# A transformer layer on one core: FFN weights loaded in pieces, and converted in four portions at the end of attention

## The chip, the cores and the metric

The kernel runs on one NeuronCore of a Trainium2 chip. The metric is the device time of one execution in microseconds (us). The engines are TensorE (PE, with its weight loads as PEld), VectorE (DVE), ScalarE (ACT), GpSimd (POOL) and SyncE (SP), which here issues every DMA. Each engine runs its own instruction list in order; they meet only at semaphores (`wait_ge`, `then_inc`).

## The reference

```python
x = hidden_states                                # (8, 512, 512) float32
x = x + layernorm(attention(layernorm(x)))       # 32 heads of 16 channels, Wq Wk Wv Wo and biases
x = x + layernorm(ffn(layernorm(x)))
# ffn: wq = w.astype(float8_e4m3fn).astype(float32) for gate_w, up_w (512, 1536) and down_w (1536, 512)
#      gate = silu((x @ gate_wq) * gate_scale);  up = (x @ up_wq) * up_scale
#      ((gate * up) @ down_wq) * down_scale
```

All of it is float32; only the FFN weights are rounded to fp8 values.

## The kernel before, in words

There are 8 batches of 512 rows. The kernel has two passes. The attention pass goes through the batches b = 0 to 7 (a "turn" each) and writes the middle rows to DRAM; the FFN pass then reads them back, batch by batch. Both passes are in one program, and the last attention turn (`last`, b = 7) already does the first work of the FFN.

A turn has STEPS = 32 steps n. A step handles one block of 128 keys for a group g = n // 4 of four heads:

- PE makes four score tiles (`scores`, L1058), and beside them four tiles for the row maxima of a later group (`maxima_scores`, L1035, 28 steps' worth of blocks ahead; so they end at step 24), then the product of the previous step's probabilities with v (`contexts`, L1070). In steps that have a side piece it also does part of a projection (`side`, L996).
- ACT turns each score tile into `probs` by Exp (L733). PE's score tiles rotate over three banks, as do the maxima tiles.
- DVE reduces each maxima tile (L827). When a group's 16 maxima are there, PE transposes them (L1047), DVE makes `max_parts` (L843, L845), and SP sends them with two small DMAs into row slots of `q_stack` (`max_rows`, L418), where they serve as the softmax's subtracted maximum. The scores of step 4g wait for them (`m_in`). So group 5's go out in step 17 and are wanted in step 20, group 7's go out in step 25 and are wanted in step 28.
- Every eight steps the denominators of two groups are taken apart (ACT L676, L677; DVE L852, L857, L861), inverted (ACT L685, L687, refined L692) and applied by four POOL multiplications (L530 to L543).

SP's list is in the order of the steps too. A DMA that stands behind another on SP is issued only after it, and all of them go into one queue (q1).

The fp8-rounded weights are made during earlier turns and kept in DRAM as `gate_rounded`, `up_rounded`, `down_rounded` (float16). In step 14 of the last turn the memory of attention's projections is free, and SP issues, one after another: the first FFN rows (`x_rows_ffn`, L476), the gate weights (L478, 1.5 MB), the up weights (L479, 1.5 MB), two scale vectors in 4-byte elements (L481, L482), the down scale spread over the partitions (L483) and the down weights (`down_rounded_in`, L484, 1.5 MB). At step 16 the stacks of group 7 are filled (`fill`, L406 to L412), at step 17 group 5's maxima go out.

DVE converts the down weights from float16 to the float32r tile `down_q`, in 12 blocks of 128x512 (L931), all at the head of step 24, ahead of that step's maxima. In step 26 it takes the statistics of the first FFN rows (`first_rows`), in step 27 it normalises them (L935), and in steps 28 to 31 PE transposes them block by block (L1043), ACT makes the high part (`xT_high_ffn`, L750) and DVE the low part (`xT_low_ffn`, L836). Behind step 31 DVE has the last denominators (L852, L857, L861).

The FFN's first batch starts on PE with `gate_up(0)` to `gate_up(2)` (L1357), of which the third waits for the first `fuse` of DVE (L1314); then come attention's last output blocks (`last_blocks`, L996 into `down_sums`), and `down` (L1371), whose first waits for all 12 converted blocks. On ACT the first Silu (L1246) stands behind the last inversion and an activation table load (L1254).

Of the kernel before, what the change touches and what calls it, by code (L numbers as in the profile page):

```python
# [26 lines left out]
P = 128  # L27
# [96 lines left out]
def attention_pass(nc, ctx, block, ident, x, Wq, bq, Wk, bk, Wv, bv, Wo, bo, ffn_weights, ffn_scales, middle):  # L124
# [12 lines left out]
    KC = H // P  # L137
# [220 lines left out]
    turns.close()  # L358
    ffn = ffn_tiles(nc, ctx, B, S, H, I)
    XS = 1024.0  # L360

    shared = Shared()
    shared.ffn, shared.minus_half, shared.XS = ffn, minus_half, XS
# [5 lines left out]
    def _(sp):  # L369
# [69 lines left out]
        def turn(b, last):  # L439
            for n in range(STEPS):  # L440
                if n % T == 0:
                    later, g = divmod(n // T + SETS - 1, G)
                    if b + later < B:
                        if b * STEPS + n:
                            sp.wait_ge(st_full, GH * (b * STEPS + n))
                        fill(b + later, g)
                if n % T == 1:
                    later, g = divmod(n // T + 1, G)
                    if b + later < B:
                        max_rows(b + later, g)  # L450
                if n == 6 and b:
                    load_residual(b, 0)
                    load_residual(b, 1)
                if n == 23 and b:
                    load_residual(b, 2)
                    load_residual(b, 3)
                    send_rows(b, 0)
                    send_rows(b, 1)
                if n == 27 and b:
                    send_rows(b, 2)  # L460
                    send_rows(b, 3)
                j = job_at(RAW_AT, b, n)
                if j is not None:
                    if j:
                        sp.wait_ge(quant, j)
                    sp.dma_start(w_raw, jobs[j][0]).then_inc(raw_in, 16)
                j = job_at(STORE_AT, b, n)
                if j is not None:
                    sp.wait_ge(quant, j + 1)
                    sp.dma_start(jobs[j][1], w_out).then_inc(quant_out, 16)  # L470
                if n == 14 and last:

                    sp.wait_ge(side_free, side_at[("k", KC - 1), b] + 1)
                    sp.wait_ge(rot_free, rot_at[("x", T - 1), b] + 1)
                    sp.wait_ge(rows_out, T * 16)
                    sp.dma_start(ffn.x_rows[:], middle[1].rearrange("(t p) h -> p t h", p=P)).then_inc(ffn.x_in, 16)  # L476
                    sp.wait_ge(quant_out, len(jobs) * 16)
                    sp.dma_start(ffn.gate_q[:], gate_d.rearrange("(c p) i -> p c i", p=P)).then_inc(ffn.w_in["gate"], 16)  # L478
                    sp.dma_start(ffn.up_q[:], up_d.rearrange("(c p) i -> p c i", p=P)).then_inc(ffn.w_in["up"], 16)  # L479
                    gate_s, up_s, down_s = ffn_scales  # L480
                    sp.dma_start(ffn.gs_in[:], gate_s.rearrange("(f p) -> p f", p=P), allow_slow_non_contiguous=True).then_inc(ffn.s_in, 16)  # L481
                    sp.dma_start(ffn.us_in[:], up_s.rearrange("(f p) -> p f", p=P), allow_slow_non_contiguous=True).then_inc(ffn.s_in, 16)  # L482
                    sp.dma_start(ffn.ds_rows[:], down_s.partition_broadcast(P)).then_inc(ffn.s_in, 16)  # L483
                    sp.dma_start(ffn.down_in[:], down_d.rearrange("(f p) h -> p f h", p=P)).then_inc(ffn.w_in["down"], 16)  # L484
                if n == 18 and b + 2 < B:
                    sp.wait_ge(rot_full, rot_at[("x", T - 1), b + 1] + 1)
                    load_x(b + 2)
# [271 lines left out]
    def _(dve):  # L759
# [161 lines left out]
        def turn(b, last):  # L921
            for n in range(STEPS):

                items = rot_step(b, n)
                before = side_end(b, n - 1)
                if last and n == 26:
                    first_rows()
                if last and n == 24:
                    dve.wait_ge(ffn.w_in["down"], 16)
                    for f in range(ffn.F):  # L930
                        dve.tensor_copy(ffn.down_q[:, f, :], ffn.down_in[:, f, :]).then_inc(ffn.down_ready, 1)  # L931
                if last and n == 27:
                    dve.wait_ge(ffn.ln_rstd["in"], 1)
                    for t in range(T):
                        dve.tensor_scalar(ffn.x_rows[:, t, :], ffn.x_rows[:, t, :], ffn.norms["in"]["mean"][:, t:t + 1],  # L935
                                          ffn.norms["in"]["rstd"][:, t:t + 1], ALU.subtract, ALU.mult).then_inc(ffn.xn_ready, 1)
                for k, (item, of) in enumerate(items):
                    reduce_maxima(of, item)
                    if k == 0 and before:
                        take(before[1], before[0])  # L940
                    if k == 1 and before and before[0][0] == "o":
                        dve.wait_ge(side_free, side_at[before] + 1)
                        stats("out", y, before[0][1])
                    if n in (1, 2) and k in (1, 2) and not last:
                        t = 2 * (n - 1) + k - 1
                        if t == 0:
                            dve.wait_ge(x_in, (b + 2) * 16)
                        stats("in", x_rows, t)
                    if n == 3 and k == 1 and not last:
                        moments("in", b + 1)  # L950
                    if n == 18 and k == 1 and b:
                        moments("out", b - 1)
                    if n % 8 == 0 and n and k == 1:
                        denominators_odd(b, n // 8 - 1)
                    if n % 8 == 0 and n and k == 2:
                        contexts_odd(b, n // 8 - 1)
                    if n % 8 == 1 and n > 1 and k == 0:
                        shuffle(n // 8 - 1)
                j = job_at(MAGIC_AT, b, n)
                if j is not None:  # L960
                    dve.wait_ge(raw_in, (j + 1) * 16)
                    dve.tensor_scalar(w_magic.bitcast(I32), w_raw.bitcast(I32), 0x7F800000, None, ALU.bitwise_and).then_inc(power, 1)  # L962
                    dve.wait_ge(power, j + 1)
                    dve.tensor_scalar(w_magic, w_magic, 2.0 ** -6, 1.5 * 2.0 ** 20, ALU.max, ALU.mult).then_inc(magic, 1)  # L964
# [183 lines left out]
def ffn_pass(nc, ctx, block, shared, ident, middle, out):  # L1148
# [184 lines left out]
    def _(pe):  # L1333
# [10 lines left out]
        def gate_up(b, f, first):  # L1344
            k = b * F + f
            if first and f == 0:
                pe.wait_ge(w_in["gate"], 16)
                pe.wait_ge(w_in["up"], 16)
                pe.wait_ge(shared.rot_free, shared.rot_items)
            elif f == 0:  # L1350
                pe.wait_ge(xTl, b * KC)
            elif f >= 2:
                pe.wait_ge(fused, k - 1)
# [64 lines left out]
```

## Time and profile before

| | us |
|---|---|
| median of 3 runs (lowest, highest) | 1727.8 (1726.58, 1728.24) |
| the profiled execution | 1726.27 |
| its span | 1724.5 |

PE is busy for 92% of the span, DVE 69%, ACT 53%, POOL 35%. Matmul ends are modelled and consecutive ones overlap, so a busy PE need not be at its peak. The chain that ended last lies 63% on PE, 21% on DVE and 7% on ACT. The mean granted clock of TensorE is 0.978 of full speed. In the 40 slices of the page, PE is busy 8 to 9 tenths or more in all but two slices after the first; those two, and a slice in which the granted clock is only 0.6, stand at 1120 to 1165 us: the second half of the last attention turn.

Times in the trace count from the start of the span. Rows of a timeline merge neighbours of one kind (x4): the first number is the start, the second the length of the merged piece; what stands in brackets is how long the engine sat idle before it, and who ended that.

### The profile page before, as it was taken

The numbers are of one execution on the slowest core, as the hardware profiler recorded it, in microseconds if no ns is written. First come the engines' busy times: TensorE is split into PE (matmuls) and PEld (weight loads), VectorE is DVE, ScalarE is ACT, GpSimd is POOL, SyncE is SP. The second block draws the span as 40 slices with busy tenths as digits, with TensorE's granted clock in tenths as the row PEclk, the third lists the DMA queues.
The fourth block names the chain that finished last, engine by engine and source line by source line (L and its number), as shares of the span: only waits on it lengthen the run. The fifth ranks groups of instructions, "written<-read, shape, count | busy, mean of one in ns | idle before, by whom it ended". The sixth has DMA issues, their size and how long they took to land.

```text
span 1724.5 us, 22880 instructions
## 1 busy us (share of the span) xinstructions
PE 1584.0 (92%) x8266; PEld 734.5 (43%) x8266; DVE 1192.2 (69%) x2200; ACT 907.9 (53%) x1624; POOL 600.8 (35%) x504
## 2 busy tenths in 40 slices
PE   4898999999999989999989999979999999999996
PEld 3433433334344333333333433314555555555553
DVE  6688888888878978888888887863354254354343
ACT  3177677666857757757766675663222222222221
POOL 4124343533632642533453362143422222222221
PEclk9799999999999999999999999969999999999998
DMA  3312122221312312212221121420121021021110
GB/s 116 86 50 69 41 58 58 83 58 42 102 32 66 99 38 58 88 50 63 64 82 50 38 84 50 141 77 25 37 74 56 19 74 49 25 73 50 49 49 25
DMA packets 81740, 105.63 MB, mean 61 GB/s; under 512 B 16214, under 2 KB 46934, under 8 KB 81624
## 3 DMA queue, kind: packets, MB, share of 16 engines
q1 hardware_dynamic: 81628, 104.17, 20.2%
q8 instruction: 66, 1.08, 0.3%
q14 instruction: 46, 0.38, 0.1%
HBM read 52.71 MB, written 21.50 MB: 43 GB/s over the span
## 4 chain that ended last, share of the span: by engine, by line
PE 63%; DVE 21%; ACT 7%; issue 5%; DMA 3%; SPq 1%; POOL 1%; POOLq 0%; ACTq 0%; DVEq 0%
PE ring L1357 19%; PE side L996 14%; PE down_sums L1371 10%; DVE maxima L827 9%; PE contexts L1070 8%; PE scores L1058 6%; PE maxima_scores L1035 4%; ACT probs L733 3%; DVE channel_shift_bits L964 1%; DVE channel_shift_bits L962 1%; DVE denominators L852 1%; DVE y L818 1%; DVE ctx_raw L857 1%; DVE qkT L811 1%; ACT qkT L660 1%
## 5 line engine op out<-in xcount | busy, mean ns | idle before, releaser
L827 DVE TENSOR_REDUCE maxima<-maxima_scores 128x1 f32<-128x512 f32 x1024 | 655.5, 680 | 106.1 <-PE maxima_scores L1035 102.3
L733 ACT ACTIVATE probs<-scores 128x512 f32<-128x512 f32 x1024 | 550.2, 602 | 301.4 <-PE scores L1058 300.1
L1035 PE MATMUL maxima_scores<-k_stack,q_stack 64*128 64x512 f16 x1024 | 338.8, 388 | 53.2 <-DVE maxima L827 53.0
L1058 PE MATMUL scores<-q_stack,k_stack 64*128 64x512 f16 x1024 | 326.7, 389 | 19.1 <-ACT probs L733 13.2
L1070 PE MATMUL contexts<-probs,v_one 128*32 128x512 f32 x2048 | 277.5, 614 | 17.7 <-ACT denominators L677 12.8
L1314 DVE SCALAR_TENSOR_TENSOR fuse<-ring,up_scale,gate 128x512 f32<-128x512 f32 x96 | 72.0, 750 | 289.2 <-PE ring L1357 280.5
L1228 POOL TENSOR_TENSOR fuse_low<-fuse,fuse_high 128x512 fp32r<-128x512 f32 x96 | 122.9, 1281 | 381.1 <-ACT fuse_high L1250 381.1
L1058 PEld LDWEIGHTS scores<-q_stack,k_stack 64*128 64x128 f16 x1024 | 67.0, 94 | 338.5 <-ACT probs L733 190.0
L1371 PE MATMUL down_sums<-down_q,fuse_high 128*128 128x512 f32 x384 | 166.7, 434 | 1.8 <-POOL fuse_low L1228 1.0
L1250 ACT CAST fuse_high<-fuse 128x512 fp32r<-128x512 f32 x96 | 59.6, 621 | 203.8 <-DVE fuse L1314 162.8
L1246 ACT ACTIVATE gate<-ring,gate_scale 128x512 f32<-128x512 f32 x96 | 66.0, 687 | 176.7 <-PE ring L1357 176.7
L1371 PE MATMUL down_sums<-down_q,fuse_low 128*128 128x512 f32 x384 | 150.5, 392 | 0.0
L1357 PE MATMUL ring<-xT_high_ffn,gate_q 128*128 128x512 f16 x384 | 146.5, 381 | 1.5 <-DVE fuse L1314 1.3
L1357 PE MATMUL ring<-xT_high_ffn,up_q 128*128 128x512 f16 x384 | 145.5, 379 | 0.0
L1357 PE MATMUL ring<-xT_low_ffn,up_q 128*128 128x512 f16 x384 | 145.5, 379 | 0.0
L1357 PE MATMUL ring<-xT_low_ffn,gate_q 128*128 128x512 f16 x384 | 145.5, 379 | 0.0
L1035 PEld LDWEIGHTS maxima_scores<-k_stack,q_stack 64*128 64x128 f16 x1024 | 71.6, 94 | 120.3 <-DVE maxima L827 115.8
L530 POOL TENSOR_TENSOR denominators<-denominators,reciprocals 128x512 f32<-128x512 f32 x32 | 40.9, 1277 | 231.3 <-ACT reciprocals L687 231.3
L547 POOL TENSOR_TENSOR channel_shift<-channel_shift,channel_shift_bits 128x512 f32<-128x512 f32 x36 | 45.6, 1267 | 170.7 <-DVE channel_shift_bits L964 170.7
L1070 PEld LDWEIGHTS contexts<-probs,v_one 128*32 128x32 f32 x2048 | 41.7, 108 | 112.8 <-issue 101.0
L537 POOL TENSOR_TENSOR denominators<-denominators,reciprocals 128x512 f32<-128x512 f32 x32 | 40.7, 1272 | 137.4 <-ACT denominators L692 81.3
L1371 PEld LDWEIGHTS down_sums<-down_q,fuse_high 128*128 128x128 f32 x384 | 72.3, 188 | 24.0 <-POOL fuse_low L1228 1.4
(196 smaller groups left out, 2431.1 us busy)
## 6 DMA issues: line engine op xcount, KB each, us to landing
q_stack<-qkT SPq DMA_DIRECT2D x192, 64.0 KB, 2.0
k_stack<-qkT SPq DMA_DIRECT2D x192, 64.0 KB, 2.0
x_rows<-in_L_attn_hidden_states SPq DMA_DIRECT2D x8, 1024.0 KB, 5.6
x_residual<-in_L_attn_hidden_states SPq DMA_DIRECT2D x32, 256.0 KB, 2.9
middle_rows<-y SPq DMA_DIRECT2D x32, 256.0 KB, 3.3
x_rows_ffn<-middle_rows SPq DMA_DIRECT2D x8, 1024.0 KB, 5.7
x_residual_ffn<-middle_rows SPq DMA_DIRECT2D x8, 1024.0 KB, 7.9
out_rows<-y_ffn SPq DMA_DIRECT2D x32, 256.0 KB, 2.2
```

What stands on the lines that cost most here:

```text
L733: act.activation(probs[:, n % 2, j, :], work[(b * (GH * STEPS) + GH * n + j) % RING][:], ACT.Exp, scale=float(D) ** -0.5).then_inc(p_full, 1)
L827: dve.tensor_reduce(maxima[:, g % 2, at:at + 1], bank[:], AX.X, ALU.max).then_inc(rot_free, 1)
L996: mm = pe.matmul(out, left[a], right[c], start=first and i == 0, stop=last and i == 2)
L1035: mm = pe.matmul(bank[:], q_st[half, s, qc * P:qc * P + P], k_st[half, s, :], start=True, stop=True)
L1058: mm = pe.matmul(work[i % RING][:], k_st[half, s, c * P:c * P + P], q_st[half, s, :], start=True, stop=True)
L1070: mm = pe.matmul(cps[32 * j:32 * j + 32, :], v_one[:, c, GH * g + j, :], probs[:, n % 2, j, :], start=(c == 0), stop=(c == T - 1))
L1228: pool.tensor_tensor(fuse_l[:, f % 2, :], fuse[:, f % 2, :], fuse_h[:, f % 2, :].bitcast(F32), ALU.subtract).then_inc(fl, 1)
L1246: act.activation(gate[:, f % 2, :], ring[:, f % 2, 0, :], ACT.Silu, scale=gs[:, f:f + 1]).then_inc(silu, 1)
L1250: act.copy(fuse_h[:, f % 2, :], fuse[:, f % 2, :]).then_inc(fh, 1)
L1314: dve.scalar_tensor_tensor(fuse[:, f % 2, :], ring[:, f % 2, 1, :], us[:, f:f + 1], gate[:, f % 2, :], ALU.mult, ALU.mult).then_inc(fused, 1)
L1357: mm = pe.matmul(ring[:, f % 2, w, :], weight[:, c, f * P:f * P + P], part[:, c, :], start=(c == 0 and i == 0), stop=(c == KC - 1 and i == 1))
L1371: mm = pe.matmul(acc[:, t, :], part[:, f % 2, toks], down_q[:, f, :], start=(f == 0 and i == 0), stop=(f == F - 1 and i == 1))
```

## The change

The gate and up weights are loaded by four DMAs each, one for each chunk c of 128 input channels (384 KB): gate at steps 15 to 18, up at steps 19 to 22. The down weights are loaded by four DMAs of three blocks (384 KB) at steps 23 to 26. The scales stay in step 14. The conversion of the down weights leaves the head of step 24; three blocks are converted at the end of each of the steps 28 to 31, the first behind a wait for all four down pieces. The waits for the weights count the pieces.

```diff
+    DOWN_PARTS = 4
@@ -475,13 +476,18 @@
                     sp.wait_ge(quant_out, len(jobs) * 16)
-                    sp.dma_start(ffn.gate_q[:], gate_d.rearrange("(c p) i -> p c i", p=P)).then_inc(ffn.w_in["gate"], 16)
-                    sp.dma_start(ffn.up_q[:], up_d.rearrange("(c p) i -> p c i", p=P)).then_inc(ffn.w_in["up"], 16)
...
-                    sp.dma_start(ffn.down_in[:], down_d.rearrange("(f p) h -> p f h", p=P)).then_inc(ffn.w_in["down"], 16)
+                if last and 15 <= n < 15 + 2 * KC:
+                    name, c = ("gate", "up")[(n - 15) // KC], (n - 15) % KC
+                    rows, dst = ((gate_d, ffn.gate_q), (up_d, ffn.up_q))[(n - 15) // KC]
+                    sp.dma_start(dst[:, c, :], rows[c * P:c * P + P, :]).then_inc(ffn.w_in[name], 16)
+                if last and 23 <= n < 23 + DOWN_PARTS:
+                    part = ffn.F // DOWN_PARTS
+                    blocks = slice((n - 23) * part, (n - 23) * part + part)
+                    sp.dma_start(ffn.down_in[:, blocks, :], down_d.rearrange("(f p) h -> p f h", p=P)[:, blocks, :]).then_inc(ffn.w_in["down"], 16)
@@ -925,10 +931,6 @@
-                if last and n == 24:
-                    dve.wait_ge(ffn.w_in["down"], 16)
-                    for f in range(ffn.F):
-                        dve.tensor_copy(ffn.down_q[:, f, :], ffn.down_in[:, f, :]).then_inc(ffn.down_ready, 1)
@@ -956,6 +958,11 @@
+                if last and n >= STEPS - DOWN_PARTS:
+                    part, i = ffn.F // DOWN_PARTS, n - STEPS + DOWN_PARTS
+                    dve.wait_ge(ffn.w_in["down"], DOWN_PARTS * 16)
+                    for f in range(i * part, (i + 1) * part):
+                        dve.tensor_copy(ffn.down_q[:, f, :], ffn.down_in[:, f, :]).then_inc(ffn.down_ready, 1)
@@ -1344,8 +1351,8 @@
-                pe.wait_ge(w_in["gate"], 16)
-                pe.wait_ge(w_in["up"], 16)
+                pe.wait_ge(w_in["gate"], KC * 16)
+                pe.wait_ge(w_in["up"], KC * 16)
```

On SP, from step 14 of the last turn on, there stood in the kernel before (`max_parts` are the maxima of group 5 and, in the same row, group 6):

```order
L476 DMA x_rows_ffn<-middle_rows 128x4x512
L478 DMA gate_q<-gate_rounded 128x4x1536
L479 DMA up_q<-up_rounded 128x4x1536
L481 DMA gate_scale_in<-in_L_ffn_gate_scale 128x12x1
L482 DMA up_scale_in<-in_L_ffn_up_scale 128x12x1
L483 DMA down_scale_rows<-in_L_ffn_down_scale 128x512
L484 DMA down_rounded_in<-down_rounded 128x12x512
L406 DMA q_stack<-zeros 32x1024
L409 DMA q_stack<-qkT 32x2x512 x3
L412 DMA k_stack<-qkT 32x2x512 x3
L418 DMA q_stack<-max_parts 2x8x128 x4
```

In the changed kernel (its lines are numbered a little higher), from behind the first FFN rows on:

```order
L480 DMA gate_scale_in<-in_L_ffn_gate_scale 128x12x1
L481 DMA up_scale_in<-in_L_ffn_up_scale 128x12x1
L482 DMA down_scale_rows<-in_L_ffn_down_scale 128x512
L486 DMA gate_q<-gate_rounded 128x1536
L407 DMA q_stack<-zeros 32x1024
L410 DMA q_stack<-qkT 32x2x512 x3
L413 DMA k_stack<-qkT 32x2x512 x3
L486 DMA gate_q<-gate_rounded 128x1536
L419 DMA q_stack<-max_parts 2x8x128 x2
L486 DMA gate_q<-gate_rounded 128x1536 x2
L486 DMA up_q<-up_rounded 128x1536 x2
```

Ahead of group 5's maxima there now stand two pieces of gate (768 KB) in place of all three weights (4.6 MB); the other pieces stand behind them.

On DVE, around the head of step 24, before:

```order
L843 TENSOR_SCALAR max_parts<-maxima_scores 16x128
L845 SCALAR_TENSOR_TENSOR max_parts<-maxima_scores,max_parts 16x128
L827 TENSOR_REDUCE maxima<-maxima_scores 128x1 x8
L931 CAST down_q<-down_rounded_in 128x512 x12
L827 TENSOR_REDUCE maxima<-maxima_scores 128x1 x2
L852 SCALAR_TENSOR_TENSOR denominators<-contexts,half_mask,denominators 128x512
```

and in the changed kernel:

```order
L849 TENSOR_SCALAR max_parts<-maxima_scores 16x128
L851 SCALAR_TENSOR_TENSOR max_parts<-maxima_scores,max_parts 16x128
L833 TENSOR_REDUCE maxima<-maxima_scores 128x1 x10
L858 SCALAR_TENSOR_TENSOR denominators<-contexts,half_mask,denominators 128x512
L833 TENSOR_REDUCE maxima<-maxima_scores 128x1
```

The twelve casts are gone from between the maxima of steps 23 and 24.

At the end of the turn, steps 28 to 31 and what follows on DVE, before:

```order
L935 TENSOR_SCALAR x_rows_ffn<-x_rows_ffn,mean_in_ffn,rstd_in_ffn 128x512 x4
L836 SCALAR_TENSOR_TENSOR xT_low_ffn<-maxima_scores,xT_high_ffn 128x4x128 x4
L852 SCALAR_TENSOR_TENSOR denominators<-contexts,half_mask,denominators 128x512
L857 SCALAR_TENSOR_TENSOR ctx_raw<-contexts,half_mask,ctx_raw 128x512
L861 STREAM_SHUFFLE denominators<-denominators 128x512
```

and in the changed kernel:

```order
L937 TENSOR_SCALAR x_rows_ffn<-x_rows_ffn,mean_in_ffn,rstd_in_ffn 128x512 x4
L842 SCALAR_TENSOR_TENSOR xT_low_ffn<-maxima_scores,xT_high_ffn 128x4x128
L965 CAST down_q<-down_rounded_in 128x512 x3
L842 SCALAR_TENSOR_TENSOR xT_low_ffn<-maxima_scores,xT_high_ffn 128x4x128
L965 CAST down_q<-down_rounded_in 128x512 x3
L842 SCALAR_TENSOR_TENSOR xT_low_ffn<-maxima_scores,xT_high_ffn 128x4x128
L965 CAST down_q<-down_rounded_in 128x512 x3
L842 SCALAR_TENSOR_TENSOR xT_low_ffn<-maxima_scores,xT_high_ffn 128x4x128
L965 CAST down_q<-down_rounded_in 128x512 x3
L858 SCALAR_TENSOR_TENSOR denominators<-contexts,half_mask,denominators 128x512
```

Three casts now stand behind each low part, and the last three stand ahead of the last denominators.

## Rows read from the trace of the kernel before

**Rows 1.** The chain that ended last: start us, us, what.
```profile
1121.99 3.03 DMA q_stack<-max_parts
```

**Rows 2.** Stretches: length, busy us of each engine, granted clock, DMA share, GB/s.
```profile
1120.80:1125.00 4.20, 0.03 (x2) 0.00 (x0) 0.69 (x1) 2.90 (x6) 1.19 (x1) 0.80 0.92 283
...
1140.50:1146.00 5.50, 0.36 (x3) 0.00 (x0) 5.50 (x10) 1.08 (x2) 2.82 (x2) 0.80 0.43 140
1146.00:1164.00 18.00, 15.96 (x56) 2.90 (x56) 9.82 (x27) 10.62 (x21) 5.64 (x5) 0.50 0.17 59
1164.00:1173.70 9.70, 7.96 (x54) 2.57 (x54) 2.84 (x5) 8.79 (x18) 1.72 (x2) 0.99 0.07 8
```

**Rows 3.** Timeline of SP's DMA issues, last turn, steps 14 to 17.
```profile
1103.17 0.97 SPq L481 DMA_DIRECT2D gate_scale_in<-in_L_ffn_gate_scale  x1
1104.19 8.32 SPq L482 DMA_DIRECT2D up_scale_in<-in_L_ffn_up_scale  x1
...
1115.76 0.43 SPq L484 DMA_DIRECT2D down_rounded_in<-down_rounded  x1
...
1121.41 13.82 SPq L418 DMA_DIRECT2D q_stack<-max_parts  x4
```

**Rows 4.** Tile down_rounded_in: its DMA from issue to landing.
```profile
DMA to landing us min/median/max: 8.9/8.9/8.9
```

**Rows 5.** ACT's timeline, steps 20 and 21 of the turn before.
```profile
991.30 0.63 ACT L687 ACTIVATE reciprocals<-reciprocals 128x512 f32<-128x512 f32 x1
...
994.88 0.73 ACT L660 ACTIVATE qkT<-side,bias_qk 128x512 f16<-128x512 f32 x1
995.46 0.77 ACT L692 ACTIVATE denominators<-denominators,two 128x512 f32<-128x512 f32 x1
996.07 2.10 ACT L733 ACTIVATE probs<-scores 128x512 f32<-128x512 f32 x4
```

**Rows 6.** ACT's timeline, last turn, steps 20 to 29.
```profile
1123.10 0.63 ACT L687 ACTIVATE reciprocals<-reciprocals 128x512 f32<-128x512 f32 x1
...
1131.26 2.17 ACT L733 ACTIVATE probs<-scores 128x512 f32<-128x512 f32 x4
...
1153.53 0.63 ACT L687 ACTIVATE reciprocals<-reciprocals 128x512 f32<-128x512 f32 x1
...
1164.52 0.62 ACT L750 ACTIVATE xT_high_ffn<-maxima_scores 128x512 f16<-128x512 f32 x1
...
1167.18 0.60 ACT L750 ACTIVATE xT_high_ffn<-maxima_scores 128x512 f16<-128x512 f32 x1
```

**Rows 7.** DVE's timeline, last turn, steps 17 to 31.
```profile
1115.39 0.28 DVE L845 SCALAR_TENSOR_TENSOR max_parts<-maxima_scores,max_parts 16x128 f16<-16x128 f32 x1
...
1139.26 6.25 DVE L931 CAST down_q<-down_rounded_in 128x512 fp32r<-128x512 f16 x12
...
1151.60 0.28 DVE L843 TENSOR_SCALAR max_parts<-maxima_scores 16x128 f16<-16x128 f32 x1 [2.37 <-PE maxima_scores L1047]
...
1167.82 0.69 DVE L836 SCALAR_TENSOR_TENSOR xT_low_ffn<-maxima_scores,xT_high_ffn 128x512 f16<-128x512 f32 x1 [1.96 <-ACT xT_high_ffn L750]
...
1173.60 0.75 DVE L852 SCALAR_TENSOR_TENSOR denominators<-contexts,half_mask,denominators 128x512 f32<-128x512 f32 x1
```

**Rows 8.** DVE's timeline inside the twelve casts, two narrow windows.
```profile
1140.60 0.76 DVE L931 CAST down_q<-down_rounded_in 128x512 fp32r<-128x512 f16 x2
...
1141.27 1.49 DVE L931 CAST down_q<-down_rounded_in 128x512 fp32r<-128x512 f16 x1
```

**Rows 9.** POOL's timeline, last turn.
```profile
1140.91 1.56 POOL L562 TENSOR_TENSOR y<-y,x_residual 128x512 f32<-128x512 f32 x1 [1.66 <-DMA x_residual<-in_L_attn_hidden_states]
...
1164.53 1.28 POOL L543 TENSOR_TENSOR ctxT_low<-ctx_raw,ctxT_high 128x512 fp32r<-128x512 f32 x1
```

**Rows 10.** PE's timeline, step 25 of the last turn, and the third gate_up.
```profile
1148.77 1.93 PE L1070 MATMUL contexts<-probs,v_one 128*32 128x512 f32 x8 [1.57 <-DVE ctx_raw L857]
...
1182.12 0.39 PE L1357 MATMUL ring<-xT_high_ffn,gate_q 128*128 128x512 f16 x1 [1.27 <-DVE fuse L1314]
```

## The prediction

> **What bounds the kernel now.** I first read the page: PE is the busiest engine and the chain mostly lies on it, but the granted clock dips in one place, at the end of the last attention turn. So I asked for the chain of that place, then for a table by stretches, then for each engine's timeline there.
>
> In the chain a DMA of 3.03 us stands between matmuls: it carries group 5's maxima [rows 1]. The table by stretches shows PE at rest twice [rows 2]. From 1120.8 to 1125.0 it does nothing, while the DMA engines are 92% busy. From 1140.5 to 1146.0 it again does next to nothing while DVE is busy for the whole stretch, and then it runs for 18 us at a granted clock of 0.50, that is at 1.2 GHz; from 1164.0 on the clock is back (0.99, 2.4 GHz), at the same kind of work. So a stall can cost more than its own length. What DVE does in the second one are the twelve casts [rows 7].
>
> **The first stall (A), and what the split loads do to it.** DVE has group 5's maxima at 1115.39 + 0.28 = 1115.7 [rows 7], but SP issues them at 1121.41 [rows 3]: it was held in step 14, where the issue of the second scale vector alone took 8.32 us behind 3 MB of weights, issued the down weights at 1115.76, and had step 16's seven stack DMAs still to issue. Once issued, the maxima wait behind the down weights: those land at 1115.76 + 8.9 = 1124.7 [rows 3, 4], and PE starts at 1125.07, right behind.
>
> In the changed kernel the three big loads are out of step 14. In the best case SP is through with step 14 about 8 us earlier; in the worst the scales still take as long (till 1115.8), then 0.4 for a gate piece, 5.2 for the stacks (from the down weights' issue at 1116.2 to the maxima's at 1121.4), 0.4 for the second piece, and the maxima go out at 1121.5 as now, but with only one 384 KB piece ahead in place of 1.5 MB: a quarter of 8.9 us. They then land at about 1124.5 in that worst case, and at 1115.7 + 1.1 + 2 + 1 = 1120 in the best. I take the nearer to the best: it is the big weights ahead of the scales that I hold for the cause of the 8.32 us, because the first scale vector, as long and of the same kind, took 0.97 us to issue [rows 3].
>
> What the stall is worth is not its 4.2 us on PE but what ACT loses, since ACT had work of its own (the last of it the inversion) until 1123.10 + 0.63 = 1123.73. From there it took 7.53 us to the first Exp of step 21 at 1131.26 [rows 6]. In the turn before, without the stall, the same way took 996.07 − 991.93 = 4.14 us, with one copy of a projection more (995.46 − 994.88 = 0.58) [rows 5], so 3.56. Gain: 7.53 − 3.56 = 3.97. Whatever PE's clock did behind this stall is inside the difference. **A: −4.0** (0 if the maxima still come at 1124.5 or later, −4.5 at most).
>
> The twelve DMAs cost SP 0.4 to 0.5 us each to issue in place of three; SP has gaps of several us between steps. The pieces ahead of group 7's maxima at step 25 (two up, two down, with residual rows and sent rows, some 2.5 MB) start from about 1130 and drain at 283 GB/s [rows 2] within 9 us, and these maxima are wanted three steps (7 us) after they are made. So I charge nothing; if that cover failed, the price would be the lateness, up to 3 us.
>
> **The second stall (B), and what moving the casts does.** The twelve casts hold DVE from 1139.26 to 1145.4, its next reduction starts 6.1 us later than it could, and PE waits for free maxima banks. DVE is full on both sides of it (the denominators of step 24 follow), and PE's `contexts` of step 25 waits for them [rows 10], so all of it is on the path. **B1: −6.1.** PE then idles under 2 us before step 25, by the same rows without the casts, and had 1.27 us before the third gate_up at full clock without harm [rows 10]. So I expect the granted clock to stay up.
>
> What the low clock cost, in two parts. First, `contexts` at 1148.77 to the maxima of group 7 at 1151.60 is 2.83 us of PE work at half clock [rows 7, 10]: half of it, 1.4, less fixed delays. **B2: −1.1** (0 to −1.4). Second, from the inversion's end at 1154.16 to the first `xT_high_ffn` at 1164.52 is 10.36 us [rows 6]. ACT's own work there is 12 Exps (four in 2.10 to 2.17), the refinement (0.6) and two half copies (1.15). At full clock a step with a high part takes 1167.18 − 1164.52 = 2.66 at most, without it 2.1; so 2.1 + 2 × (2.1 to 2.6) + 0.6 + 1.15 = 8.05 to 9.05. **B3: −1.9** (−1.3 to −2.3). Steps 29 to 31 were already at full clock and stay.
>
> The Trainium skill (TensorE: Matmul & The Clock Gate, "HAM oscillation") says that gaps in which PE idles for a DMA throttle it and make the work behind each gap run at half speed. By that rule both B2 and B3 come back once the gaps are gone; the trace agrees, with 0.50 behind a gap of 5.3 us and 0.99 at 1164 to 1173.7. Without clock recovery the sum would be 3.0 smaller.
>
> **What the casts cost where they are now.** One cast takes 0.34 us in a row of them (two in 0.76) [rows 8]; three take 1.1. In steps 28 to 30 DVE idles 1.96 us between low parts [rows 7], waiting for ACT: 1.1 fits, cost 0. The three casts of step 31 stand between the last low part and the last denominators, which started at 1173.60, at once when PE was done [rows 7]. They push these by 1.1 − 0.1, and behind them lie in a row: shuffle, inversion on ACT, POOL, refinement, table load, the first Silu, the first fuse, and the third gate_up, which already waited 1.27 for it [rows 10]. Nothing there has slack. **C: +1.0** (+0.7 to +1.5).
>
> The wait for the down pieces in step 28: the last piece stands behind the maxima of group 7, which move to about 1140.5 (1151.60 − 4.0 − 6.1 − 1.1); it goes out by 1142.5, and lands by 1147 (half of the 8.9 us for two pieces). The first cast wants it behind the first low part, at 1165.86 − 13.1 = 1152.8. Cover 5 us, cost 0. `down` on PE wants the casts 20 us later.
>
> Sum: −4.0 − 6.1 − 1.1 − 1.9 + 1.0 = −12.1. The FFN pass shifts as a whole. The profiled execution took 1726.27 (span 1724.5), so 1714.2; it lies 1.5 under the median of 1727.8, which would give 1715.7. I say **1715.0**.
>
> **The rivals.**
>
> Rival 1, the first stall stays: the scale vectors' 4-byte elements, not the weights ahead of them, are what holds SP, or the pieces and stacks keep the queue full. For it: the 8.32 us stand at a scale vector, and the down scale's issue behind it is slow too. Against it: the first scale vector was issued in 0.97. Then A is worth 0 to −1: 1715 + 3.5 = 1718.5; and PE gets its low stretch there as before.
>
> Rival 2, DVE and POOL collide. A cast that meets a POOL operation takes 1.49 instead of about 0.42 (two in 0.76): one at 1141.27 lasts until POOL's addition, which ran from 1140.91 to 1142.47, is over, and that addition took 1.56 instead of 1.28 [rows 8, 9]. In step 28 POOL has four multiplications, the last ending at 1165.81, and DVE was done with the first low part at 1167.82 − 1.96 = 1165.86 [rows 7, 9]; with the earlier ACT the casts could fall on the last of them. One or two blocked casts add 1.1 each, of which DVE's idle 1.96 − 1.1 = 0.9 hides most: 1715 + 0.5 to +2, so 1716.5. The Trainium skill (SBUF — State Buffer, on the shared port pair) has it as a rule: a cast in a two-port mode and a GpSimd operation exclude each other for a whole instruction. The trace agrees (1.49 against 0.42); where the rule bit in all three casts of step 28, the sum would be 2.3 worse.
>
> Rival 3, slower than before: the wait for the down pieces. All 12 casts stand behind it on DVE, and behind them every low part of steps 29 to 31, which PE's first gate_up needs, and the last denominators. If the last piece landed later than about 1152.8 + 12.1 = 1165, the change would lose. For it: the piece stands behind residual rows, sent rows and the maxima on one queue. Against it: even with a whole 8.9 us per piece it lands by 1160, which gives 1722. Time: above 1728, say 1731.
>
> Rival 4, the change gains nothing since ACT or DVE take the place of the idle: DVE has 9.82 us of work in the 18 us behind the casts and ACT 10.62 [rows 2], so neither is full; 1726.
>
> **How the numbers follow.** Forecast 0.70; rival 1 0.13; rival 2 0.12; rival 3 0.03; rival 4 0.02. The forecast's own terms reach from −4.5 − 6.1 − 1.4 − 2.3 + 0.7 = −13.6 to −3 − 6.1 − 0 − 1.3 + 1.5 = −8.9, so 1712 to 1718.5; with rivals 1 and 2 the range is 1711.5 to 1720. A change of 0.2% (3.5 us) is about what a measurement of this kernel can tell from none. Faster by more: 0.94; within: 0.03; slower: 0.03.
>
> **What would show it.** SP's second scale vector issues in under 3 us and group 5's maxima before 1118; no DMA piece in the chain at step 20; the granted clock 1.00 from 1108 to the FFN but for a slice; ten reductions in a row on DVE across steps 23 and 24; three casts in a row four times, 0.34 us apart, DVE idle before each low part but shorter; and the wait of PE before the third gate_up at 2.3 us instead of 1.27. It is wrong if PE idles in steps 18 to 28 as long as before, if the first cast is preceded by a wait for the DMA, or if the clock still falls to 0.50 after step 24.

## The result, and the profile after

| | before | changed |
|---|---|---|
| median, us (4 runs each) | 1727.19 | 1719.24 |
| lowest to highest | 1725.54 to 1728.24 | 1716.83 to 1720.45 |
| profiled execution (span) | 1726.27 (1724.5) | 1716.83 (1715.0) |

The ratio is 0.9953, with a 95% interval of 0.9936 to 0.9970: 8 us faster, where 12 were forecast. A second measurement of the same kernel gave 1716.47 against 1726.34, ratio 0.9942 (0.9929 to 0.9955). The ratios here are worked out from all runs, and are not quite the quotients of the medians.

Both stalls are gone. SP's issues of the changed kernel in steps 14 to 17 (start us, us, line, what), which answer to [rows 3]:

```profile
1100.44 0.51 SPq L480 DMA_DIRECT2D gate_scale_in<-in_L_ffn_gate_scale  x1
1100.99 2.28 SPq L481 DMA_DIRECT2D up_scale_in<-in_L_ffn_up_scale  x1
1103.63 1.84 SPq L482 DMA_DIRECT2D down_scale_rows<-in_L_ffn_down_scale  x1
...
1114.37 1.13 SPq L419 DMA_DIRECT2D q_stack<-max_parts  x2
1115.54 0.88 SPq L486 DMA_DIRECT2D gate_q<-gate_rounded  x2
```

The second scale vector takes 2.28 us to issue instead of 8.32, and group 5's maxima go out at 1114.37, the moment DVE has them. DVE's timeline around step 24 and in steps 28 to 31, which answers to [rows 7]:

```profile
1128.97 6.44 DVE L833 TENSOR_REDUCE maxima<-maxima_scores 128x1 f32<-128x512 f32 x10
1135.34 0.74 DVE L858 SCALAR_TENSOR_TENSOR denominators<-contexts,half_mask,denominators 128x512 f32<-128x512 f32 x1
...
1139.11 0.28 DVE L849 TENSOR_SCALAR max_parts<-maxima_scores 16x128 f16<-16x128 f32 x1 [1.18 <-PE maxima_scores L1054]
...
1151.97 0.69 DVE L842 SCALAR_TENSOR_TENSOR xT_low_ffn<-maxima_scores,xT_high_ffn 128x512 f16<-128x512 f32 x1 [5.14 <-ACT xT_high_ffn L756]
1152.58 1.09 DVE L965 CAST down_q<-down_rounded_in 128x512 fp32r<-128x512 f16 x3
1155.71 0.69 DVE L842 SCALAR_TENSOR_TENSOR xT_low_ffn<-maxima_scores,xT_high_ffn 128x512 f16<-128x512 f32 x1 [2.05 <-ACT xT_high_ffn L756]
```

Ten reductions in a row, then the denominators; three casts in 1.09 us behind the first low part, with no wait for a DMA. But the granted clock still falls to 0.50, that is to 1.2 GHz; I call this half clock. The stretches of the changed kernel (length, busy us of PE, PEld, DVE, ACT, POOL, granted clock, DMA share, GB/s), to be held against [rows 2]:

```profile
1113.70:1117.10 3.40, 3.40 (x14) 0.59 (x15) 2.67 (x13) 0.76 (x2) 1.48 (x2) 0.50 0.36 97
...
1117.00:1144.00 27.00, 21.20 (x130) 5.03 (x130) 22.63 (x47) 24.40 (x47) 13.40 (x13) 1.00 0.54 172
1144.00:1155.00 11.00, 9.90 (x44) 2.49 (x36) 3.61 (x8) 7.87 (x16) 5.96 (x5) 0.53 0.34 125
1155.00:1171.00 16.00, 12.86 (x73) 4.79 (x72) 7.89 (x17) 9.81 (x18) 4.00 (x4) 1.00 0.19 67
1171.00:1175.20 4.20, 4.20 (x12) 1.52 (x13) 0.75 (x1) 2.43 (x4) 4.12 (x4) 0.59 0.00 0
```

PE has no long wait in the 20 us before 1144.4; the longest is this one, of 1.34 us, from its timeline:

```profile
1125.80 1.06 PE L1077 MATMUL contexts<-probs,v_one 128*32 128x512 f32 x8 [1.34 <-ACT denominators L683]
```

Still the clock is at 0.50 for 10.2 us from 1144.4 on; and again for 3.4 us from 1171.7 on, behind PE's longest wait there, before the third gate_up. (The low stretch from 1113.7 to 1117.1 lies at the start of the stage that is cut out below. Eleven of the thirteen traces of this study have one there; the kernel before had its own from 1123.3 to 1130.1 instead, behind the first stall. What this early one costs is not shown.) The wait before the third gate_up and the work behind it, from PE's timeline and then from the chain (start us, us, what), to be held against [rows 10]:

```profile
1170.94 0.39 PE L1364 MATMUL ring<-xT_high_ffn,gate_q 128*128 128x512 f16 x1 [2.21 <-DVE fuse L1321]
```
```profile
1170.94 5.31 PE ring L1364 x16
1176.25 11.20 PE down_sums L1003 x48
```

In the chain of the kernel before the same 16 matmuls took 3.63 us, behind a wait of 1.27.

**One stage holds the whole change.** From DVE's first operation on group 5's finished maxima (L843, L849 after) to the first `down` matmul (L1371, L1378 after), every trace can be cut at the same events, here from the starts in the timelines, in us. In brackets stand the events that end a part. (On the page of the kernel before, the dips of PE and of the clock lie in one and the same slice, 1121 to 1164 us, with PE at 7 tenths and the clock at 0.6; the other slice in which PE is below 8 tenths is the last of the span, and not here.)

| kernel | a (group 6's maxima) | b (group 7's) | c (first high part) | d (fourth high part) | e (last denominators) | f (first output block) | g (first down) | stage |
|---|---|---|---|---|---|---|---|---|
| before | 18.50 | 18.01 | 12.92 | 7.78 | 1.30 | 11.79 | 12.38 | 82.68 |
| changed | 14.70 | 10.65 | 12.21 | 8.87 | 2.25 | 13.46 | 12.38 | 74.52 |

The stage is 8.2 us shorter. Behind it both kernels take the same time to the end of the span (526.7). Ahead of it executions of any of these kernels differ by up to 4.4 us (the stage starts at 1113.8 to 1118.2 in the traces of this study); so medians of five or six runs carry an uncertainty of about 1.5 us. The stage, read from a trace, is free of that, but it is one execution: half clocks that come and go move it by 1 us between two traces of one kernel ("casts in step 27" and "step 27 again" below). In these two traces the changed kernel was 1.3 us ahead when the stage began, which lies within this spread.

### The profile page after: what moved, and what is told of

It reads as the page before. It is cut to its first block, busy times and chain, and to the rows that moved or that the text cites. A ratio compares the mean times of both kernels' runs of the same rounds, so it can differ in the third digit from the quotient of the medians.

```text
span 1715.0 us, 22889 instructions
## 1 busy us (share of the span) xinstructions
PE 1581.7 (92%) x8266; PEld 734.0 (43%) x8266; DVE 1189.7 (69%) x2200; ACT 907.5 (53%) x1624; POOL 600.5 (35%) x504
## 4 chain that ended last, share of the span: by engine, by line
PE 63%; DVE 20%; ACT 7%; issue 5%; DMA 2%; SPq 1%; POOL 1%; POOLq 0%; ACTq 0%; DVEq 0%
PE ring L1364 19%; PE side L1003 14%; PE down_sums L1378 10%; DVE maxima L833 9%; PE contexts L1077 7%; PE scores L1065 5%; PE maxima_scores L1042 4%; ACT probs L739 3%; DVE channel_shift_bits L971 1%; DVE channel_shift_bits L969 1%; DVE denominators L858 1%; DVE y L824 1%; DVE qkT L817 1%; DVE ctx_raw L863 1%; PE maxima_scores L1050 1%
## 5 line engine op out<-in xcount | busy, mean ns | idle before, releaser
L1378 PE MATMUL down_sums<-down_q,fuse_high 128*128 128x512 f32 x384 | 166.7, 434 | 1.8 <-POOL fuse_low L1235 1.0
L1378 PE MATMUL down_sums<-down_q,fuse_low 128*128 128x512 f32 x384 | 150.5, 392 | 0.0
L1378 PEld LDWEIGHTS down_sums<-down_q,fuse_high 128*128 128x128 f32 x384 | 72.3, 188 | 24.0 <-POOL fuse_low L1235 1.4
```

The costliest lines, as they stand in the source:

```text
L1378: mm = pe.matmul(acc[:, t, :], part[:, f % 2, toks], down_q[:, f, :], start=(f == 0 and i == 0), stop=(f == F - 1 and i == 1))
```

## The experiments

All were timed beside the kernel before (medians 1726.34, 1726.01 and 1725.05 in the three groups). The stage and its parts are read from each run's own trace.

| run | median | ratio (95%) | a | b | c | d | e | f | stage |
|---|---|---|---|---|---|---|---|---|---|
| changed, again | 1716.47 | 0.9942 (0.9929 to 0.9955) | 14.71 | 10.65 | 12.23 | 8.87 | 2.25 | 13.46 | 74.55 |
| last casts behind | 1716.07 | 0.9940 (0.9928 to 0.9952) | 15.63 | 10.65 | 12.04 | 9.00 | 1.30 | 11.80 | 72.81 |
| filled steps | 1715.66 | 0.9938 (0.9925 to 0.9951) | 15.63 | 11.95 | 10.68 | 7.79 | 2.25 | 11.78 | 72.45 |
| both | 1713.53 | 0.9924 (0.9912 to 0.9936) | 14.70 | 11.08 | 11.71 | 7.79 | 1.30 | 11.79 | 70.77 |
| loads only | 1722.91 | 0.9979 (0.9969 to 0.9989) | 14.70 | 18.01 | 12.92 | 7.79 | 1.30 | 11.79 | 78.89 |
| casts only | 1719.41 | 0.9967 (0.9955 to 0.9979) | 18.96 | 10.65 | 12.87 | 7.78 | 2.26 | 13.46 | 78.35 |
| whole loads later | 1718.88 | 0.9959 (0.9946 to 0.9972) | 14.71 | 10.66 | 12.06 | 9.00 | 2.24 | 13.48 | 74.52 |
| casts in step 27 | 1715.73 | 0.9939 (0.9927 to 0.9952) | 15.63 | 10.66 | 10.65 | 7.79 | 1.30 | 11.80 | 70.20 |
| step 27 again | 1714.26 | 0.9934 (0.9921 to 0.9946) | 15.63 | 11.69 | 10.65 | 7.78 | 1.31 | 11.79 | 71.24 |
| step 27, filled | 1713.14 | 0.9925 (0.9913 to 0.9937) | 15.64 | 10.64 | 10.66 | 7.79 | 1.30 | 11.79 | 70.20 |
| filled earlier too | 1714.52 | 0.9935 (0.9923 to 0.9947) | 14.58 | 10.64 | 10.67 | 7.78 | 1.30 | 11.80 | 69.14 |

**The changed kernel again.** No edit.

> The changed kernel once more, beside the three that follow. Theory: 8 us under the kernel before (1719), and its trace again has a stretch at half clock in steps 26 to 29 and one behind the third gate_up's wait of 2.2 us. Rival: these two are chance of one execution, and other executions lack one or both; then the medians of the kernel would lie nearer to 1715.

Its trace repeats the first to 0.03 us in every part of the stage, both half clocks included. So these two are not chance of one execution. The rival does not fall wholly: the median is nearer to 1716 than to 1719, the traced execution (1718.88) was among the slowest of the six, and what the faster ones had in the stage is not known. That they gained ahead of the stage is likely and not shown.

**The two halves of the change.** Loads only: the loads as in the changed kernel, but the down pieces at steps 17 to 20, and the casts where they were.

```diff
-                if last and 23 <= n < 23 + DOWN_PARTS:
+                if last and 17 <= n < 17 + DOWN_PARTS:
...
@@ DVE
+                if last and n == 24:
+                    dve.wait_ge(ffn.w_in["down"], DOWN_PARTS * 16)
+                    for f in range(ffn.F):
+                        dve.tensor_copy(ffn.down_q[:, f, :], ffn.down_in[:, f, :]).then_inc(ffn.down_ready, 1)
...
```

> Only the loads are moved: gate and up in eight pieces as in the changed kernel, the down weights in four pieces at steps 17 to 20 (behind group 5's maxima), and all twelve casts at the head of step 24 as before. Theory: stall A goes and B stays: 4 us under the kernel before (1723), half of the change's gain. Rival: the loads had nothing to do with the stall's cost, since ACT was busy anyway: within 1 us of before.

Casts only: the loads as before, the casts as in the changed kernel.

```diff
-                if last and n == 24:
-                    dve.wait_ge(ffn.w_in["down"], 16)
-                    for f in range(ffn.F):
...
+                if last and n >= STEPS - 4:
+                    part, i = ffn.F // 4, n - STEPS + 4
+                    dve.wait_ge(ffn.w_in["down"], 16)
+                    for f in range(i * part, (i + 1) * part):
...
```

> Only the casts are moved: the loads stay whole and in step 14 as before, the casts go three a step into steps 28 to 31. Theory: stall A stays, B goes: 6.2 + 1.2 of stall and clock gained, 0.9 and perhaps the 1.7 of clock behind the third gate_up lost: 4 to 6 us under before (1722). Rival: with A's stall still there the half clock behind it runs on and eats more of it: 2 to 3 us.

The stage is 3.79 us shorter with the loads alone and 4.33 with the casts alone; together 8.12, against 8.16 for the whole change. So the halves add, and each theory held: the first half lies all in part a, the second in part b, less what parts e and f give back. That they add to the hundredths is partly chance: against the kernel before, "casts only" lost 0.46 in part a; and in c and d together it gained 0.05, while the changed kernel lost 0.38. Its half clock there is 6.8 us long and not 10.2:

```profile
1150.40:1157.20 6.80, 6.54 (x26) 1.39 (x26) 2.13 (x7) 4.20 (x9) 3.51 (x3) 0.50 0.15 58
```

By the medians the halves are 3.1 and 6.6 us; their ratios allow 1.9 to 5.4 and 3.6 to 7.8, and the stage's numbers lie in both. In the trace of casts only, the old stall is whole again, first SP's issues, then the chain:

```profile
1105.08 8.76 SPq L482 DMA_DIRECT2D up_scale_in<-in_L_ffn_up_scale  x1
...
1122.47 1.13 SPq L418 DMA_DIRECT2D q_stack<-max_parts  x2
```
```profile
1123.06 3.51 DMA q_stack<-max_parts
```

**Pieces or place.** Each weight in one DMA, gate at step 17, up at 18, down at 22.

```diff
-                if last and 15 <= n < 15 + 2 * KC:
...
+                if last and n in (17, 18):
+                    rows, dst = ((gate_d, ffn.gate_q), (up_d, ffn.up_q))[n - 17]
+                    sp.dma_start(dst[:], rows.rearrange("(c p) i -> p c i", p=P)).then_inc(ffn.w_in[("gate", "up")[n - 17]], 16)
...
+                if last and n == 22:
+                    sp.dma_start(ffn.down_in[:], down_d.rearrange("(f p) h -> p f h", p=P)).then_inc(ffn.w_in["down"], 16)
...
```

> The changed kernel, but with the three weights loaded whole: gate at step 17 (behind group 5's maxima), up at step 18, down at step 22. Theory: what counts is that the maxima's DMAs are ahead of the bulk, not the twelve pieces: the same time as the changed kernel, within 0.7 us. Rival: whole loads hold the queue so that group 6's or group 7's maxima land late: a wait of PE of 1 us or more in step 24 or 28, and 2 to 5 us slower than the changed kernel.

The stage is 74.52 us, the changed kernel's to the hundredth. The twelve pieces gain nothing here; what helps is that the maxima are issued ahead of the bulk. The rival falls.

**The last three casts.** Behind the last shuffle instead of ahead of the last denominators.

```diff
-                if last and n >= STEPS - DOWN_PARTS:
+                if last and STEPS - DOWN_PARTS <= n < STEPS - 1:
...
@@ behind the turn's last shuffle(O - 1)
+            if last:
+                for f in range(ffn.F - ffn.F // DOWN_PARTS, ffn.F):
+                    dve.tensor_copy(ffn.down_q[:, f, :], ffn.down_in[:, f, :]).then_inc(ffn.down_ready, 1)
```

> The changed kernel with the last three casts behind the last denominators and the shuffle instead of ahead of them. Theory: the wait of PE before the third gate_up is 1.3 us again instead of 2.2, no half clock follows it, and the kernel gains 0.9 + 1.7 = 2.6 us over the changed one. Rival A: the half clock behind this wait has nothing to do with its length, and only 0.9 us is gained. Rival B: the denominators wait for PE and not for the casts; no gain.

PE's wait before the third gate_up, in this trace:

```profile
1173.84 0.39 PE L1367 MATMUL ring<-xT_high_ffn,gate_q 128*128 128x512 f16 x1 [1.28 <-DVE fuse L1324]
```

Part e falls by 0.95 and part f by 1.66: 2.6 us, as the theory said, and both rivals fall as far as the trace goes. In this execution part a was 0.93 longer than in the changed kernel, with a half clock in it (see the last run), so the stage is only 1.7 shorter; and the median moved by 0.4, which is less than medians can tell. On the clock the finding needs care: of the traces with a wait of 2.21 here, four (changed, again, casts only, whole loads) have the half clock behind it, and one (filled steps) has not; of the eight with 1.27 or 1.28, none has. So the longer wait makes it likely, not certain.

**Filling PE's steps.** Two more score matmuls into an unused bank in each of steps 25 to 28.

```diff
+                if last and 25 <= n < 29:
+                    g, c = divmod(n, T)
+                    s = (g % SETS) * 2
+                    for _ in range(2):
+                        pe.matmul(side[:], k_st[0:64, s, c * P:c * P + P], q_st[0:64, s, :], start=True, stop=True)
```

> The changed kernel with two more score matmuls in each of the steps 25 to 28, written to a bank that nobody reads (0.22 us each at full clock, 1.7 us in all). Theory: the half clock of steps 26 to 29 comes from PE having too little to do between ACT's Exps; filled, the granted clock stays at 1.00 from step 25 to 31 and up to 2 us are gained, less what of the fill does not fit beside ACT: 0.5 to 2 us faster than the changed kernel. Rival: the clock is lowered by something else (the end of the maxima work, a gap of 1 to 2 us), the half clock stays, and the fill costs up to 1.7 us, at half clock 3.4.

The same ten us of the two traces, first the changed kernel again, then filled:

```profile
1146.00:1156.00 10.00, 8.91 (x38) 1.69 (x30) 3.63 (x9) 7.05 (x14) 6.04 (x5) 0.52 0.41 149
```
```profile
1146.00:1156.00 10.00, 8.53 (x53) 2.57 (x50) 5.34 (x17) 9.40 (x20) 6.57 (x6) 1.00 0.49 176
```

Filled, the clock is 1.00, and parts c and d are 10.68 and 7.79 instead of 12.21 and 8.87: 2.6 us, more than the 1.9 that I had forecast from the clock there. The fill in step 25 stands ahead of group 7's transposition, and part b is 11.95 instead of 10.65. Only about 0.4 of that is the fill: in the next run, with the same fill and the clock at 1.00, it is 11.08. The rest goes with a half clock that reaches 2 us into part b here, as it does in "step 27 again":

```profile
1130.59:1134.00 3.41, 3.15 (x19) 0.53 (x16) 2.37 (x7) 2.18 (x5) 3.33 (x4) 0.70 0.21 40
```

**Both.**

> Both edits: last casts behind the denominators, and the filled steps. Theory: their gains add, 3 to 4.5 us under the changed kernel, about 1715. Rival: as in the single edits; if only the first does anything, 2.6 under it or 0.9.

The edits are those of the two runs before. The median is 1713.53, 2.9 us under the changed kernel's of the same group; the stage is 3.8 us shorter. The single gains in the stage, 1.7 and 2.1, add to that too, but by chance: the half clock in part a that both single runs had is absent here (0.93), both had found part f 1.7 shorter, which can be had only once, and part c is 1.0 longer than in "filled steps". This trace still has a short low stretch (0.81 over 1145 to 1151), so with a fill it was absent once and short once (3.4 us instead of 10.2).

**All casts in step 27.** There DVE sat idle for 5.14 us in the changed kernel.

```diff
-                if last and n >= STEPS - DOWN_PARTS:
-                    part, i = ffn.F // DOWN_PARTS, n - STEPS + DOWN_PARTS
+                if last and n == 27:
                     dve.wait_ge(ffn.w_in["down"], DOWN_PARTS * 16)
-                    for f in range(i * part, (i + 1) * part):
+                    for f in range(ffn.F):
```

> The changed kernel with all twelve casts at the end of step 27, where DVE sat idle for 5.1 us before the first low part (12 x 0.34 = 4.1 us of casts), and none in steps 28 to 31. POOL has four multiplications of 1.27 us back to back there. Theory, casts and POOL exclude each other: three or four casts take up to 1.5 us each, the block takes 7 to 8 us instead of 4.1, the low parts come 2 to 3 us late; gain at the end 0.9 to 2.6; in all 0 to 2 us slower than the changed kernel or equal. Rival, they don't hinder each other here: the block takes 4.1 us and the kernel gains 1 to 2.6 us over the changed one.

DVE's timeline, then POOL's:

```profile
1151.23 4.11 DVE L964 CAST down_q<-down_rounded_in 128x512 fp32r<-128x512 f16 x12
1155.26 0.68 DVE L842 SCALAR_TENSOR_TENSOR xT_low_ffn<-maxima_scores,xT_high_ffn 128x512 f16<-128x512 f32 x1
```
```profile
1151.35 5.12 POOL L543 TENSOR_TENSOR denominators<-denominators,reciprocals 128x512 f32<-128x512 f32 x1 [1.99 <-ACT denominators L698]
1156.55 1.27 POOL L545 TENSOR_TENSOR ctxT_high<-ctx_raw,denominators 128x512 fp32r<-128x512 f32 x1
```

The two do exclude each other, but the other way round from my theory: the casts came first, ran at full speed (4.11 us for twelve), and POOL's multiplication lasted 5.12 us instead of 1.27: it ended 1.13 us behind the last cast, about its own length. Nothing waited for POOL (none of the parts c to f is longer for it), so it cost nothing. The stage is 70.20: 12.5 us under before, and 4.3 under the changed kernel. By the medians the gain is smaller: 10.3 us under before, where the changed kernel had 8.0 and 9.9.

**Step 27 again, and filled.** The half clock of steps 26 to 29 was absent from the step 27 trace, although the first cast (1151.23) comes 7.6 us behind group 7's maxima (1143.60), and in the changed kernel the clock has fallen by 1144.4, 5.3 us behind them. A cast can't have kept it up. I took it for chance.

> The kernel with all twelve casts in step 27 once more. Its first trace had no half clock in steps 26 to 29, though PE's work up to there is that of the changed kernel. Theory: that was chance, and this trace has the half clock there again, with 1 to 2.7 us more between group 7's maxima and the first gate_up; the stretch from group 5's maxima to the first down is then 70.5 to 72.5 us. Rival: moving the casts keeps the clock up, and the stretch is 69.3 to 70.3 us again.

It was absent again: parts c and d are the same to 0.01. The stage, 71.24, still lies in the range of my theory, but by luck: part b is 1.03 longer. An earlier half clock, which had ended inside part a in the first trace (at 1132.29), here reached 2.4 us into part b. The first microseconds of part b, in the first trace and then in this one:

```profile
1132.94:1135.60 2.66, 2.41 (x17) 0.64 (x16) 2.49 (x7) 2.30 (x5) 2.58 (x3) 1.00 0.04 9
```
```profile
1132.67:1136.00 3.33, 3.31 (x18) 0.51 (x15) 2.13 (x6) 1.94 (x4) 3.25 (x4) 0.64 0.17 23
```

So my expectation fell, and I have no cause to put in its place; with five traces that have the half clock of steps 26 to 29 (changed, again, last casts behind, whole loads, casts only) and two that have not, chance isn't shown either.

The two filled kernels: fill in steps 26 to 28, and in the second also three matmuls in each of steps 20 and 21.

```diff
+                if last and (20 <= n < 22 or 26 <= n < 29):
+                    g, c = divmod(n, T)
+                    s = (g % SETS) * 2
+                    for _ in range(3 if n < 22 else 2):
+                        pe.matmul(side[:], k_st[0:64, s, c * P:c * P + P], q_st[0:64, s, :], start=True, stop=True)
```

> All twelve casts in step 27, and two more score matmuls in each of steps 26 to 28. Theory: no half clock in steps 26 to 29 whatever its chance, and the fill is hidden beside ACT: the stretch from group 5's maxima to the first down is 69.3 to 70.5 us, and the median 11 to 13 us under before. Rival: the fill stands in the way of scores that ACT waits for, 0.2 us a step, 0.7 us slower than without.

> As the last, and three more score matmuls in each of steps 20 and 21, where PE is busy for a third of 3 us while ACT inverts and copies. Three of five traces have a half clock right behind it that makes the way from group 5's to group 6's maxima 15.6 us instead of 14.7. Theory: with the fill it is 14.7 in this trace, and the stretch to the first down 69.3. Rival: the dip a few us earlier, in steps 18 and 19, sets whether there is one, and the fill changes nothing; or the fill delays the contexts of step 21 by up to 0.6 us.

The fill at 26 to 28 hides beside ACT (parts b to d unchanged), and shows no gain over a trace that had no low stretch. The fill at 20 and 21 goes with a part a of 14.58, under the 14.70 of the others that have no half clock there. But of the ten other traces with the loads out of step 14, five have none there either, without this fill, so this is consistent with the theory and no proof. Its stage of 69.14 is the shortest; the medians of the two (1713.14 and 1714.52) don't separate them. The best kernels of the study, by medians, are "both" and "step 27, filled", 12 to 13 us under before, and 2 to 3 under the change by the medians (3.8 and 4.3 in the stage).

## Why the prediction was right, and where it was not

The time was forecast 4.2 us too low (1715.0), inside the range. It is inside by luck: the range had been widened for rivals 1 and 2, and neither occurred. The forecast's own terms ended at −8.9 us and 1718.5 (and took A at −3 there, though A's own worst case was 0); measured are −8.2 in the stage and 1719.24, and 1716.47 the second time. And of the three signs of being wrong that I had named, one showed: the clock fell to 0.50 after step 24. By its own steps, with the stage's parts as the measure:

- **A, stall of the maxima: right.** −3.8 against −4.0, shown alone by loads only. What held SP were the weights ahead of the scale vectors: without them the second one takes 2.1 to 2.6 us to issue in all eleven traces, with them 8.3 and 8.8. Rival 1 falls.
- **B1 and B2: right.** Part b −7.4 against −6.1 − 1.1 = −7.2.
- **B3, the clock given back: the step that failed.** I forecast −1.9 from full clock in steps 25 to 28, on the words "So I expect the granted clock to stay up", argued from a wait of 1.27 us that had done no harm elsewhere. The price was right: in "casts in step 27", at full clock, the way from the inversion's end (1146.16) to the first high part (1154.25) is 8.09 us against 10.36 before. The assumption was wrong: in the changed kernel the clock fell all the same. Part c gave −0.7; and part d, which had been at full clock before, lost 1.1, since the low stretch now reached into step 29. Together +0.4 in place of −1.9. "Filled steps" shows the difference to be clock: the same place, 2.6 us shorter at 1.00. Why it falls there stays open. The maxima run 28 tiles, that is seven steps, ahead of their use and end at step 24, so PE has least to do in just these steps; but the two traces of the casts in step 27 have the same work on PE, and no fall.
- **C, the last casts: right in the direct part, short in what follows.** Part e +0.95 against +1.0. But the longer wait of PE, 2.2 us, was mostly followed by half clock over the third gate_up: part f +1.7, not in my sum. "Last casts behind" gives back both.
- **The wait for the down pieces: right**, no wait; rival 3 never came near.
- **Rival 2, casts against POOL: did not occur** in the changed kernel (1.09 for each three), but by little, and likely only since the low clock had made the casts late: the first began at 1152.58, and POOL's last multiplication had run from 1151.33 for 1.27 us. In "filled steps" and "both", with a faster part c, the first three casts met it, and took 2.11 and 2.08 us; DVE's idle hid it, as I had written (part d 7.79, nothing lost). In step 27 POOL was the one that waited. The Trainium skill (SBUF — State Buffer, on the shared port pair) says that whichever starts first holds the pair and the other is blocked; the traces agree in both directions, 1.49 for a cast before, 5.12 for a multiplication here.

DVE in "filled steps", around the first casts:

```profile
1153.87 0.69 DVE L842 SCALAR_TENSOR_TENSOR xT_low_ffn<-maxima_scores,xT_high_ffn 128x512 f16<-128x512 f32 x1 [3.58 <-ACT xT_high_ffn L756]
1154.47 2.11 DVE L965 CAST down_q<-down_rounded_in 128x512 fp32r<-128x512 f16 x3
```

In sum: −0.2 on B1 and B2, +0.2 on A, +2.3 on B3 with part d, and +1.7 on C's clock make up the 3.9 us between −12.1 and the stage's −8.2. On the clock I drew on the Trainium skill's rule about gaps for a DMA (TensorE: Matmul & The Clock Gate, "HAM oscillation"), and read it backwards: that gaps bring half speed does not say that without them it stays away. The trace has it behind many short waits for ACT, with PE busy 4.77 of 6.00 us from 1140 to 1146:

```profile
1140.00:1146.00 6.00, 4.77 (x23) 0.81 (x23) 4.91 (x17) 4.67 (x9) 2.29 (x2) 0.87 0.75 245
```

## What to carry to other kernels

Where all DMAs go out in one order, as here, issue the few kilobytes that someone waits for ahead of the megabytes that nobody needs yet; in this kernel their order counted, and not the size of the pieces. A block of conversions belongs where its engine is idle and nothing waits behind it: look for the longest idle before a wait, and ask what stands directly behind the block on the same engine. When a stall is removed from a stage in which PE is lightly loaded, count the clock as unsure, and price both levels.

## What the runs showed of the hardware that I had not expected

- The granted clock fell to 0.50 at 1144.4 with no idle of PE over 1.34 us in the 20 us ahead of it. With two more matmuls of 0.22 us a step the low stretch was absent ("filled steps") or 3.4 us long instead of 10.2 ("both"); with the casts in step 27 and no fill it was absent too, in both traces, and why is open.
- Twelve casts in a row kept POOL out for the whole row (5.12 us instead of 1.27, 5.11 or 5.12 in all four traces): it did not get in between two of them, while a single cast that came second waited for one POOL operation only (1.49 us).
- The issue of a DMA itself took up to 8.8 us on SP with 4 MB issued just ahead of it (rows of 1 MB, gate and up), and 2.1 to 2.6 with the 1 MB of rows alone.
